# Loads of a vision block's head split over two engines' queues, with the embedding weights in one transfer

## The chip, the cores and the metric

One Trainium2 chip. The kernel runs on 8 cores at once, each on its own 8 of 64 images, with no exchange between cores. The time is the device time of the slowest core, in microseconds (us).

## What is computed

The reference is one block of a vision model: patch embedding, a mixing layer in the manner of RWKV, and a feed-forward layer whose operands are quantized to FP4 values and back. Cut to what matters:

```python
patches = patchify(x, 16)                                   # 64 x 36 x 768
h = concat([cls, patches @ W.T + b]) + pos_enc              # 64 x 37 x 256

xt = layernorm(layernorm(h), ln_w, ln_b); x_prev = shift(xt)   # the second is the mixing layer's own
K, V = (xt * m + x_prev * (1 - m)) @ W.T                    # m, W of each
R = sigmoid((xt * mr + x_prev * (1 - mr)) @ Wr.T)
S = scan(S * sigmoid(time_decay) + K)
h = h + layernorm(h) + (R * (S * exp(time_first) + K) * V) @ Wo.T

fp4(x): scale = max|x| over blocks of 16 / 6; round x / scale to the FP4 grid; times scale
u = fp4(layernorm(h)); hid = silu(u @ fp4(w_gate).T) * (u @ fp4(w_up).T)
h = h + fp4(hid) @ fp4(w_down).T
```

## The kernel before

Each core holds 296 tokens (8 images of 37) in three tiles of 111, 111 and 74 tokens. All data of a core fits in SBUF, so every tensor is loaded once, at the start. There are no loops over stages: each engine has a list of small steps, written out by hand, which it runs in that order; semaphores join the lists. A step that has to wait stops everything behind it on its engine.

**Loads.** All but one are issued by SyncE (lines 294 to 305), in this order: gate and up part 0 (384 KB), embedding half 0 (384 KB), patches 0 (333 KB), embedding half 1 (384 KB), the positions `pos` and `pos_b` (128 KB each), part 1 (384 KB), patches 1 (333 KB), patches 2 (222 KB), parts 2 and 3 (384 and 256 KB), the mixing weights `att_t` (1,024 KB), the down weights `dn_nat` (704 KB). Then SyncE waits for results and stores them. ScalarE issues one load, the small vectors `vec` (7 KB, line 440, called at 600), before its other steps. Each load has its own semaphore; the two halves of the embedding weights have one each (line 231).

**The embedding.** `embed(j)` (line 1036) waits for patches j; for tile 0 it waits at chunk 0 for weight half 0 and at chunk 3 for half 1 (lines 1042, 1043). Six products of 128 features accumulate (line 1045; each fp32 matmul leaves two records), and a seventh adds the positions (line 1049), after GpSimd has added `pos` and `pos_b` (`positions`, line 354). Before it, `warm` (line 1032) keeps TensorE busy with products of the identity.

**VectorE** begins (lines 868 to 884) with block maxima, scales and inverses of gate and up part 0 (`block_max(0)`, line 707, to `scaled(0)`, line 726), `magic(0)` (line 734) and `round_by_m(0)` (line 317); then `block_max(1)`, `embed_stats(0)` (line 769), `block_scale(1)`, `embed_mean(0)`, `block_inverse(1)`, `embed_variances(0)` (line 782) and `scaled(1)` (line 726), and goes on through part 2 and 3, the other embedding tiles, mixing and feed-forward.

**GpSimd** (lines 389 to 394): constants, `positions` (line 356), `back_by_m(0)` (line 323) and `dequant(0)` (line 329) on part 0, and then `ln1_small(0)`, the small layernorm steps of tile 0.

**ScalarE** (lines 600 to 610): the load, `negative_identity`, `decay_tables`, `first_factors` (each with a function table loaded ahead of it), `magnitude(0)` and `magnitude(1)` (line 529), `norm(0)`, the copies of the first weight part, `residual(0)`, and `scale_weights(2)` (line 489), the first user of the mixing weights.

Of the kernel before, what the change touches and what calls it, by code (L numbers as in the profile page):

```python
# [31 lines left out]
FC = FEAT // P  # L32
# [27 lines left out]
W_PARTS = [(0, 3), (6, 9), (3, 6), (9, NU)]  # L60
# [41 lines left out]
def bank_of(*job):  # L102

    order, pool = (A_ORDER, A_BANKS) if job in A_ORDER else (B_ORDER, B_BANKS)
    n = order.index(job)
    return pool[n % len(pool)], n // len(pool)
# [36 lines left out]
def build(nc, patches, w_embed, vectors, w_mix, pos_enc, pos_add, w_gate_up, w_down, out):  # L143
# [3 lines left out]
    with ctx:  # L147
        def sb(name, shape, dt=F32):
            return ctx.enter_context(nc.sbuf_tensor(name, shape, dt))

        def sem(name):
            return ctx.enter_context(nc.semaphore(name))
# [16 lines left out]
        gu_nat = sb("gu_nat", [P, NU, C])  # L169
        dn_nat = sb("dn_nat", [P, KC, INNER])  # L170
        w_t = sb("w_t", [P, FC, C])
        att_t = sb("att_t", [P, 4, KC, C])
# [55 lines left out]
        s_const = sem("constants_made")  # L228
        s_par = sem("positions_loaded")
        s_pos = sem("positions_added")  # L230
        s_w = [sem(f"embed_weight_loaded{i}") for i in range(2)]
        s_att = sem("mixing_weights_loaded")
        s_gu = [sem(f"gate_up_loaded{i}") for i in range(len(W_PARTS))]
        s_dn = sem("down_loaded")
# [34 lines left out]

        @block.sync  # L270
        def _(sp):
            def load_part(i):
                i0, i1 = W_PARTS[i]
                sp.dma_start(gu_nat[:, i0:i1, :], w_gate_up[:, i0:i1, :]).then_inc(s_gu[i], 16)

            def load_patches(j):
                cols = slice(FC * FIRST[j], FC * (FIRST[j] + COUNT[j]))
                sp.dma_start(patch_t[:, cols], patches[:, cols]).then_inc(s_x[j], 16)

            def load_embed(i):  # L280
                half = slice(i * FC // 2, (i + 1) * FC // 2)
                sp.dma_start(w_t[:, half, :], w_embed[:, half, :]).then_inc(s_w[i], 16)

            def load_positions():
                sp.dma_start(pos[:, :], pos_enc).then_inc(s_par, 16)
                sp.dma_start(pos_b[:, :], pos_add).then_inc(s_par, 16)

            def load_mixing():
                sp.dma_start(att_t[:, :, :, :], w_mix).then_inc(s_att, 16)

            def load_down():
                sp.dma_start(dn_nat[:, :, :], w_down).then_inc(s_dn, 16)

            load_part(0)
            load_embed(0)
            load_patches(0)
            load_embed(1)
            load_positions()
            load_part(1)
            load_patches(1)  # L300
            load_patches(2)
            load_part(2)
            load_part(3)
            load_mixing()
            load_down()
            for j in range(TILES):
                bank, used = bank_of("dn", j)
                sp.wait_ge(free[bank], used + 1)
                for r0, r1 in STORES[j]:
                    sp.dma_start(out_v[FIRST[j] + r0:FIRST[j] + r1, :], res[r0:r1, j, :]).then_inc(s_out, 16)  # L310
            sp.wait_ge(s_out, 16 * sum(len(rows) for rows in STORES))
# [125 lines left out]
        def _(act):  # L437

            def load_vectors():
                act.dma_start(vec[:, :, :], vectors).then_inc(s_vec, 16)  # L440

            def decay_tables():

                act.wait_ge(s_vec, 16)
                act.wait_ge(s_const, CONSTANTS)
                for g in range(len(GROUPS)):
                    grid = decay_t[g][:, :, :].rearrange("p k (i t) -> p k i t", t=T)
                    none = zero[:, 0:WIDTH[g]].rearrange("p (i t) -> p i t", t=T)[:, :, 1:T]
                    for k in range(KC):
                        nc.scalar.activation(grid[:, k, :, 1:T], none, ACT.Sigmoid,  # L450
                                             bias=vec[:, 5, k:k + 1]).then_inc(s_decay, 1)
# [132 lines left out]
            def negative_identity():  # L584
                act.wait_ge(s_const, CONSTANTS)
                nc.scalar.activation(minus[:, :], ident[:, :], ACT.Copy, scale=-1.0).then_inc(s_minus, 1)
# [5 lines left out]
            def down_out(n):  # L592
# [4 lines left out]
                nc.scalar.activation(dn_t[0:rows, c0:c1, :].rearrange("p c n -> p (c n)"),  # L597
                                     banks[bank][0:rows, 0:(c1 - c0) * C], ACT.Copy).then_inc(free[bank], 1)

            load_vectors()  # L600
            negative_identity()
            decay_tables()
            first_factors()
# [412 lines left out]
        def _(pe):  # L1016
            def take(*job):

                bank, used = bank_of(*job)
                if used:  # L1020
                    pe.wait_ge(free[bank], used)
                return banks[bank], full[bank]
# [13 lines left out]
            def embed(j):  # L1036

                n = COUNT[j]
                pe.wait_ge(s_x[j], 16)
                ps, done = take("em", j)  # L1040
                for c in range(FC):
                    if j == 0 and c % (FC // 2) == 0:
                        pe.wait_ge(s_w[2 * c // FC], 16)
                    at = FC * FIRST[j] + c * n
                    nc.tensor.matmul(ps[0:n, 0:C], patch_t[:, at:at + n], w_t[:, c, :], start=(c == 0), stop=False)  # L1045
                if j == 0:
                    pe.wait_ge(s_const, CONSTANTS)
                    pe.wait_ge(s_pos, 1)
                nc.tensor.matmul(ps[0:n, 0:C], ident[0:n, 0:n], pos[0:n, :], start=False, stop=True).then_inc(done, 1)
# [157 lines left out]

            warm()
            embed(0)
            embed(1)  # L1210
            turn_weights(0)
            embed(2)
            turn_z(0)
            leave_rest(0, 0)
# [110 lines left out]
```

## Time and profile before

| | us |
|---|---|
| time before, median of 3 runs | 79.75 (79.42 to 80.1) |
| the profiled execution's own time | 79.76 |
| its span, slowest core (6) | 77.7 |
| spans of the 8 cores | 76.2 to 77.7 |
| busy in the span: TensorE / VectorE / ScalarE / GpSimd | 62.9 / 59.0 / 44.0 / 45.8 |
| loads: bytes read, queue of SyncE | 5.18 MB in about 21 us |

The span runs from the first to the last instruction of a core; the time also holds what lies around it. The page divides the span into 40 equal slices (here 1.94 us each) and gives the busy share of each engine in tenths. A row of the timeline gives the start and the duration of a group of instructions, the engine, the line, what it writes and reads, and in brackets how long the engine stood idle before it and what ended that. Engines are PE (TensorE), PEld (its weight load), DVE (VectorE), ACT (ScalarE), POOL (GpSimd), SPq (SyncE's issues). The landing of a load shows where an instruction waits for it, or as time from issue to landing.

### The profile page before, as it was taken

How to read it: one execution, taken by the hardware profiler on the slowest of the kernel's cores; microseconds unless marked ns; L12 is line 12 of the kernel's file. 1: busy time of each engine (PE TensorE's matmuls, PEld its weight loads, DVE VectorE, ACT ScalarE, POOL GpSimd, SP SyncE). 2: the span in 40 equal slices, each digit the busy share in tenths (PEclk: the TensorE clock that was granted, in tenths of full speed). 3: DMA queues.
4: the chain of work that ended last, by engine and by line, in shares of the span. 5: the costliest groups of instructions: out<-in, count | busy, mean ns of one | idle time of the engine just before them, and what ended most of it. 6: DMA issues, size and time to landing. Idle time of an engine off the chain costs nothing. (4 is left out here: it accounts for less than half of the span.)

```text
span 77.7 us, 1174 instructions; the slowest of 8 cores (76.2 to 77.7 us)
## 1 busy us (share of the span) xinstructions
PE 62.9 (81%) x332; PEld 50.4 (65%) x332; DVE 59.0 (76%) x158; ACT 44.0 (57%) x128; POOL 45.8 (59%) x82
## 2 busy tenths in 40 slices
PE   0990399999994925899987399799999999999930
PEld 0980377788693914898887297678878578555510
DVE  0085604199999999999999979679999999996020
ACT  4999000019969690485992897996865654333200
POOL 6100049562899998076358699922858998984000
PEclk9999999999999999759999999999999999999996
DMA  0969999998100000000000000000000000020201
GB/s 11 292 153 245 273 318 326 361 315 297 75 0 0 13 0 0 0 8 0 0 0 0 0 0 0 0 0 8 0 0 0 0 0 0 0 59 0 59 0 39
DMA packets 2405, 5.54 MB, mean 71 GB/s; under 512 B 440, under 2 KB 1120, under 8 KB 2272
## 3 DMA queue, kind: packets, MB, share of 16 engines
q1 hardware_dynamic: 2256, 5.47, 23.8%
q8 instruction: 2, 0.03, 0.2%
q10 hardware_dynamic: 144, 0.01, 0.1%
q14 instruction: 3, 0.02, 0.1%
HBM read 5.18 MB, written 0.30 MB: 71 GB/s over the span
## 5 line engine op out<-in xcount | busy, mean ns | idle before, releaser
L1045 PE MATMUL bank<-w_t,patch_t 128*111 128x256 f32 (+1 forms) x36 | 11.0, 468 | 3.2 <-DMA patch_t<-in_patches 3.2
L1138 PE MATMUL bank<-gu_t,x_dqt 128*111 128x512 f32 (+3 forms) x54 | 12.8, 383 | 0.0
L1045 PEld LDWEIGHTS bank<-w_t,patch_t 128*111 128x111 f32 (+1 forms) x36 | 7.5, 212 | 5.9 <-DMA patch_t<-in_patches 3.5
L1138 PEld LDWEIGHTS bank<-gu_t,x_dqt 128*111 128x111 f32 (+1 forms) x54 | 8.4, 164 | 2.3
L1168 PE MATMUL bank<-dn_t,h_dqt 128*111 128x256 f32 (+3 forms) x36 | 9.1, 386 | 0.0
L707 DVE TENSOR_REDUCE bank<-gu_nat 128x48 f32<-128x768 f32 (+1 forms) x4 | 3.5, 890 | 7.0 <-DMA gu_nat<-in_w_gate_up 7.0
L529 ACT ACTIVATE q_abs<-gu_nat 128x768 bf16<-128x768 f32 (+1 forms) x4 | 3.2, 794 | 9.8 <-DVE gu_nat L726 9.8
L1084 PE MATMUL bank<-mixed,att_t 128*128 128x111 f32 (+1 forms) x32 | 5.6, 323 | 3.0 <-DVE mixed L793 2.0
L734 DVE TENSOR_SCALAR q_abs<-q_abs 111x256 bf16<-111x256 bf16 (+5 forms) x15 | 6.9, 459 | 1.2 <-ACT q_abs L529 0.9
L1030 PE MATMUL bank<-ident 128*128 128x128 f32 x30 | 5.7, 360 | 2.0 <-POOL cst L344 2.0
L1084 PEld LDWEIGHTS bank<-mixed,att_t 128*128 128x128 f32 x32 | 4.9, 205 | 3.4 <-issue 3.3
L793 DVE SCALAR_TENSOR_TENSOR mixed<-xt,one_minus,mixed 128x108 f32<-128x108 f32 (+1 forms) x8 | 6.7, 882 | 0.0
L1168 PEld LDWEIGHTS bank<-dn_t,h_dqt 128*111 128x111 f32 (+3 forms) x36 | 5.3, 164 | 2.1 <-issue 1.1
L1030 PEld LDWEIGHTS bank<-ident 128*128 128x128 f32 x30 | 5.2, 266 | 2.0 <-POOL cst L344 2.0
L329 POOL TENSOR_TENSOR hid<-hid,q_scale 111x256 f32<-111x256 f32 (+3 forms) x9 | 5.5, 620 | 1.7 <-DVE hid L753 1.0
L329 POOL TENSOR_TENSOR gu_nat<-gu_nat,q_scale 128x768 f32<-128x768 f32 (+1 forms) x4 | 5.5, 1385 | 1.0 <-DVE gu_nat L323 0.9
L356 POOL TENSOR_TENSOR pos<-pos,pos_b 128x256 f32<-128x256 f32 x1 | 0.7, 722 | 8.5 <-DMA pos_b<-in_pos_add 8.5
L529 ACT ACTIVATE q_abs<-hid 111x256 bf16<-111x256 f32 (+3 forms) x9 | 3.5, 398 | 3.8 <-DVE hid L726 3.8
L720 DVE RECIPROCAL bank<-q_scale 111x16 f32<-111x16 f32 (+6 forms) x18 | 5.4, 306 | 0.2
L317 POOL TENSOR_TENSOR gu_nat<-gu_nat,q_abs 128x768 f32<-128x768 f32 (+1 forms) x3 | 4.4, 1480 | 1.8 <-DVE q_abs L734 1.8
L317 POOL TENSOR_TENSOR dn_nat<-dn_nat,q_abs 128x704 f32<-128x704 f32 x2 | 3.3, 1638 | 3.3 <-DVE q_abs L734 3.3
L317 POOL TENSOR_TENSOR hid<-hid,q_abs 111x256 f32<-111x256 f32 (+2 forms) x7 | 4.8, 696 | 0.5 <-DVE q_abs L734 0.2
(107 smaller groups left out, 160.4 us busy)
## 6 DMA issues: line engine op xcount, KB each, us to landing
gu_nat<-in_w_gate_up SPq DMA_DIRECT2D x3, 384.0 KB, 8.4
att_t<-in_w_mix SPq DMA_DIRECT2D x1, 1024.0 KB, 11.6
w_t<-in_w_embed SPq DMA_DIRECT2D x2, 384.0 KB, 6.8
dn_nat<-in_w_down SPq DMA_DIRECT2D x1, 704.0 KB, 12.6
patch_t<-in_patches SPq DMA_DIRECT2D x2, 333.0 KB, 7.9
gu_nat<-in_w_gate_up SPq DMA_DIRECT2D x1, 256.0 KB, 9.2
patch_t<-in_patches SPq DMA_DIRECT2D x1, 222.0 KB, 8.5
out<-res SPq DMA_DIRECT2D x2, 96.0 KB
```

The source lines that it names most:

```text
L317: engine.tensor_tensor(v, v, q_abs[u][0:n, :], ALU.add).then_inc(s_q[u], 1)
L329: engine.tensor_tensor(blocks(v), blocks(v), q_scale[u][0:n, :].unsqueeze(2).broadcast_to([n, nb, BLK]), ALU.mult).then_inc(s_q[u], 1)
L529: nc.scalar.activation(q_abs[u][0:n, :], value[u], ACT.Abs, scale=MAGIC).then_inc(s_q[u], 1)
L707: nc.vector.tensor_reduce(q_max[u][0:n, :], blocks(value[u]), AX.X, ALU.max, apply_absolute_value=True).then_inc(s_q[u], 1)
L720: nc.vector.reciprocal(q_inv[u][0:n, :], q_scale[u][0:n, :]).then_inc(s_q[u], 1)
L734: nc.vector.tensor_scalar(q_abs[u][0:n, :], q_abs[u][0:n, :], 1.5 * MAGIC, None, ALU.max).then_inc(s_q[u], 1)
L793: nc.vector.scalar_tensor_tensor(own, prev, one_minus[:, m, k:k + 1], own, ALU.mult, ALU.add).then_inc(s_mixed, 1)
L1030: nc.tensor.matmul(banks[bank][:, 0:P], ident[:, :], ident[:, :], start=True, stop=True)
L1045: nc.tensor.matmul(ps[0:n, 0:C], patch_t[:, at:at + n], w_t[:, c, :], start=(c == 0), stop=False)
L1084: last = nc.tensor.matmul(ps[:, d * w:(d + 1) * w], att_t[:, m, k, d * P:(d + 1) * P], mixed[:, m, k, lo:hi], start=(k == 0), stop=(k == K ...
L1138: last = nc.tensor.matmul(ps[0:n, 0:2 * cn], x_dqt[a][:, j, k, 0:n], gu_t[w][:, k, 2 * c0:2 * (c0 + cn)], start=(k == a == w == 0), stop=( ...
L1168: last = nc.tensor.matmul(ps[0:n, 0:C], h_dqt[0:rows, j, c, 0:n], dn_t[0:rows, c, :], start=(c == 0), stop=(c == IC - 1))
```

## The change

SyncE now issues seven loads: the embedding weights as one transfer of 768 KB, patches 0, both positions, patches 1 and 2, and the down weights. ScalarE issues six, ahead of its other steps: gate and up part 0, the vectors, parts 1, 2 and 3, and the mixing weights. The embedding weights have one semaphore, and `embed(0)` waits for it once, before its first product. Nothing else differs: same bytes, same arithmetic, same order of all other steps.

```diff
-        s_w = [sem(f"embed_weight_loaded{i}") for i in range(2)]
+        s_w = sem("embed_weight_loaded")
@@ block.sync
-            def load_embed(i):
-                half = slice(i * FC // 2, (i + 1) * FC // 2)
-                sp.dma_start(w_t[:, half, :], w_embed[:, half, :]).then_inc(s_w[i], 16)
+            def load_embed():
+                sp.dma_start(w_t[:, :, :], w_embed).then_inc(s_w, 16)
...
-            load_part(0)
-            load_embed(0)
+            load_embed()
             load_patches(0)
-            load_embed(1)
             load_positions()
-            load_part(1)
             load_patches(1)
             load_patches(2)
-            load_part(2)
-            load_part(3)
-            load_mixing()
             load_down()
@@ block.scalar
+            def load_part(i):
+                i0, i1 = W_PARTS[i]
+                act.dma_start(gu_nat[:, i0:i1, :], w_gate_up[:, i0:i1, :]).then_inc(s_gu[i], 16)
+
+            def load_mixing():
+                act.dma_start(att_t[:, :, :, :], w_mix).then_inc(s_att, 16)
...
+            load_part(0)
             load_vectors()
+            load_part(1)
+            load_part(2)
+            load_part(3)
+            load_mixing()
             negative_identity()
@@ embed(j)
-                    if j == 0 and c % (FC // 2) == 0:
-                        pe.wait_ge(s_w[2 * c // FC], 16)
+                    if j == 0 and c == 0:
+                        pe.wait_ge(s_w, 16)
```

## Rows read from the trace of the kernel before

**Rows 1.** The page: VectorE's busy share in 40 slices, in tenths.

```profile
DVE  0085604199999999999999979679999999996020
```

**Rows 2.** Spans of three cores, with their granted TensorE clock.

```profile
core 3: 76.2 us, clock 0.955
...
core 5: 77.2 us, clock 0.956
core 6: 77.7 us, clock 0.969
```

**Rows 3.** Timeline of core 6, the head: start, duration, engine, line, operation, idle before.

```profile
2.14 0.43 SPq L282 DMA_DIRECT2D w_t<-in_w_embed  x1
...
3.58 0.74 SPq L274 DMA_DIRECT2D gu_nat<-in_w_gate_up  x1
...
4.12 0.96 DVE L707 TENSOR_REDUCE bank<-gu_nat 128x48 f32<-128x768 f32 x1 [4.12 <-DMA gu_nat<-in_w_gate_up]
...
8.11 0.96 DVE L317 TENSOR_TENSOR gu_nat<-gu_nat,q_abs 128x768 f32<-128x768 f32 x1
...
8.96 5.46 PE L1045 MATMUL bank<-w_t,patch_t 128*111 128x256 f32 x12 [3.18 <-DMA patch_t<-in_patches]
10.72 0.72 POOL L356 TENSOR_TENSOR pos<-pos,pos_b 128x256 f32<-128x256 f32 x1 [8.54 <-DMA pos_b<-in_pos_add]
...
11.97 0.96 DVE L707 TENSOR_REDUCE bank<-gu_nat 128x48 f32<-128x768 f32 x1 [2.90 <-DMA gu_nat<-in_w_gate_up]
```

**Rows 4.** Timeline of core 6, from the embedding to `scaled(1)`.

```profile
14.96 2.75 PE L1045 MATMUL bank<-w_t,patch_t 128*111 128x256 f32 x12
15.17 0.43 DVE L769 BATCH_NORM_STATS2 stats<-bank 111x6 f32<-111x256 f32 x1 [2.24 <-PE bank L1049]
...
16.11 0.15 DVE L782 SCALAR_TENSOR_TENSOR var<-cst,mv 111x2 f32<-111x2 f32 x1
16.23 0.95 DVE L726 SCALAR_TENSOR_TENSOR gu_nat<-gu_nat,bank 128x768 f32<-128x768 f32 x1
```

**Rows 5.** Timeline of core 5, the same stretch.

```profile
10.44 1.55 PE L1045 MATMUL bank<-w_t,patch_t 128*111 128x256 f32 x6 [0.48 <-DMA w_t<-in_w_embed]
11.89 0.72 POOL L356 TENSOR_TENSOR pos<-pos,pos_b 128x256 f32<-128x256 f32 x1 [9.71 <-DMA pos_b<-in_pos_add]
...
13.89 2.84 PE L1045 MATMUL bank<-w_t,patch_t 128*111 128x256 f32 x12 [0.47 <-DMA patch_t<-in_patches]
14.30 1.50 POOL L329 TENSOR_TENSOR gu_nat<-gu_nat,q_scale 128x768 f32<-128x768 f32 x1
14.54 1.27 DVE L782 SCALAR_TENSOR_TENSOR var<-cst,mv 111x2 f32<-111x2 f32 x1
15.73 0.94 DVE L726 SCALAR_TENSOR_TENSOR gu_nat<-gu_nat,bank 128x768 f32<-128x768 f32 x1
```

**Rows 6.** Timeline of core 3, the start of the embedding and `scaled(1)`.

```profile
8.68 4.25 PE L1045 MATMUL bank<-w_t,patch_t 128*111 128x256 f32 x12 [2.90 <-DMA patch_t<-in_patches]
...
14.68 0.94 DVE L726 SCALAR_TENSOR_TENSOR gu_nat<-gu_nat,bank 128x768 f32<-128x768 f32 x1
```

**Rows 7.** Stretches of core 6: length, busy time per engine, clock, DMA share, GB/s.

```profile
0.00:4.00 4.00, 2.00 (x9) 2.00 (x10) 0.00 (x0) 2.83 (x3) 1.41 (x22) 1.00 0.63 150
4.00:9.00 5.00, 1.82 (x10) 1.53 (x8) 3.86 (x7) 3.65 (x8) 0.00 (x0) 1.00 0.88 218
14.00:16.00 2.00, 2.00 (x8) 1.56 (x8) 0.83 (x5) 0.00 (x0) 0.71 (x2) 1.00 1.17 374
30.00:42.00 12.00, 10.97 (x62) 10.18 (x61) 11.93 (x23) 7.75 (x20) 6.32 (x6) 0.86 0.00 1
```

**Rows 8.** The embedding weights on core 6: landing of the two halves, half 1 last.

```profile
DMA to landing us min/median/max: 5.8/6.8/7.7
```

**Rows 9.** Timeline of core 6, ScalarE: `magnitude(0)` and the first use of the mixing weights.

```profile
6.84 0.84 ACT L529 ACTIVATE q_abs<-gu_nat 128x768 bf16<-128x768 f32 x1
...
19.82 0.54 ACT L489 ACTIVATE own_w<-att_t,vec 128x256 f32<-128x256 f32 x1
```

More of the change, by code:

```diff
@@ L271, in _ @@
         def _(sp):
-            def load_part(i):
-                i0, i1 = W_PARTS[i]
-                sp.dma_start(gu_nat[:, i0:i1, :], w_gate_up[:, i0:i1, :]).then_inc(s_gu[i], 16)
             def load_patches(j):
@@ L286, in load_positions @@
                 sp.dma_start(pos_b[:, :], pos_add).then_inc(s_par, 16)
-            def load_mixing():
-                sp.dma_start(att_t[:, :, :, :], w_mix).then_inc(s_att, 16)
             def load_down():
                 sp.dma_start(dn_nat[:, :, :], w_down).then_inc(s_dn, 16)
-            load_part(0)
-            load_embed(0)
+            load_embed()
             load_patches(0)
-            load_embed(1)
             load_positions()
-            load_part(1)
             load_patches(1)
             load_patches(2)
-            load_part(2)
-            load_part(3)
-            load_mixing()
             load_down()
```

## The prediction

> **What bounds the kernel now.** I read the 40 slices of the page first, for the stages: VectorE (DVE) is idle for much of the first eight and then runs at nine tenths or more almost to the end [rows 1]. So there is a head, in which data arrives, and a long body in which VectorE works in a fixed order. Next I asked what joins the two, by comparing cores, since all of them run the same program and differ only in when things landed. The point to watch is the start of `scaled(1)`, VectorE's line 726 on the second part of the gate and up weights; I call it M. On core 3 M is 14.68, on core 5 15.73, on core 6 16.23 [rows 4 to 6], and their spans are 76.2, 77.2 and 77.7 [rows 2]. The differences are 61.52, 61.47 and 61.47: whatever moves M moves the end by the same amount. VectorE has no slack behind M (11.93 of 12 us busy from 30 to 42 [rows 7]). So the question is only what the change does to M on the slowest core.
>
> Two chains end in M, and the later one counts.
> - The embedding. On core 6, `embed(0)` begins at 8.96, when the first patches land, and takes 5.46 for its 12 records; the positions' matmul of line 1049 follows, and VectorE's statistics begin at 15.17, 6.21 after the start. M follows 1.06 later [rows 3, 4]. The same work on the next tile runs in 2.75 (line 1045 at 14.96), half the time: the first group runs at the lower of TensorE's two clocks (1.2 GHz), the second at 2.4, although the granted clock reads 1.00 throughout; it comes after 3.18 us of idling [rows 3]. On core 3 the first group took 4.25, from 8.68, and there M is 6.00 after its start [rows 6]; on core 6 it is 7.27.
> - The positions. On core 5, GpSimd's line 356 begins at 11.89, when `pos_b` lands; `back_by_m(0)` and `dequant(0)` follow, and end at 14.30 + 1.50 = 15.80. VectorE's line 782, 0.15 on core 6, takes 1.27 here and ends with GpSimd's `dequant(0)`; M is at 15.73, 3.84 after `pos_b` [rows 4, 5]. VectorE evidently can't get through while GpSimd runs that instruction.
> On core 6 the second chain would give 10.72 + 3.84 = 14.56 [rows 3], so the embedding decides there, by 1.67.
>
> **The bytes.** All loads on one queue land nearly in the order of issue. On core 6: gate and up part 0 (384 KB) at 4.12; with embedding half 0 and patches 0 (1,101 KB) at 8.96; with half 1 (1,485 KB) at 2.14 + 7.7 = 9.84, on core 5 at 10.44; with both positions (1,741 KB) at 10.72 and 11.89; with part 1 (2,125 KB) at 11.97 [rows 3, 5, 8].
>
> **The change, part by part.**
> 1. One wait and one transfer for `w_t`. `embed(0)` can't start on half of the weights any more. Ahead of it SyncE's queue holds 768 + 333 = 1,101 KB, as many as before. But the same 16 DMA engines now serve ScalarE's queue too. If the queues take turns transfer by transfer, gate and up part 0 goes by meanwhile, and `embed(0)` starts when exactly those four loads have landed that before ended with half 1: 9.84 on core 6, 10.44 on core 5. If they take turns row by row (6 KB rows against 3 KB), weights and part 0 are through at 1,152 KB and patches 0 takes some 350 KB of part 1 along: about 1,835 KB, between `pos_b` and part 1: 10.72 + 94/384 x 1.25 = 11.0 on core 6, 12.1 on core 5. If ScalarE's queue takes nothing: 8.96. I take 10.1, the middle of 9.84 and 10.44. Ends: 8.96 and 11.0 (and 12.1 for the unluckiest core).
> 2. TensorE's clock. The warming matmuls still end at about 5.8, so TensorE idles over 4 us instead of 3.18, and after 3.18 it was already at the lower clock. The start to M takes 6.00 to 7.27 [rows 4, 6]. The slowest of eight cores sets the time, so I take 7.27. M = 10.1 + 7.27 = 17.4, against 16.23: **+1.15 us**. With 6.00 it would be -0.1.
> 3. Positions. `pos_b` now has 1,357 KB of SyncE's ahead or in it instead of 1,741, and, by turns, parts 0, 1 and the vectors with it (2,132 KB): about where part 1 landed before, 11.97. Plus 3.84: M at 15.8, and 17.0 if it comes at 1.17 later, as `pos_b` does on core 5. Hidden by step 2, with 0.4 to spare at the least.
> 4. ScalarE's start. It issues five more DMAs before its first activation: one of SyncE's took 0.43 early on and 0.74 at 3.58 [rows 3], so 2.2 to 3.7 us more. Behind them queue, in order, `negative_identity`, `decay_tables`, `first_factors` and `magnitude(0)`, which starts at 6.84 [rows 9] with no slack on its own engine. It then starts at 9.0 to 10.5. VectorE's `magic(0)` and `round_by_m(0)` wait for it; they ended 2.23 later (8.11 + 0.96 = 9.07), now at 11.3 to 12.8. Their cover is the wait for part 1 that ends at 11.97 now [rows 3] and for the embedding after it. GpSimd's `back_by_m(0)` would start at 12.8 at the latest, and 3.84 less the addition's own 0.72 is 3.1: M at 15.9, hidden. If part 0 lands only with the weights (1,152 KB, 9.1), the same sum is 9.1 + (9.07 - 4.12) = 14.05, + 3.1 = 17.2: nearly as late as step 2 alone.
> 5. SyncE issues six loads fewer, five moved and one merged. No load shown was held up by its issue (landing comes over 5 us behind it), and the stores are issued only at the end. Nothing gained.
> 6. Patches 1 and 2, mixing weights, down weights. Core 5's `embed(1)` already waited until 13.89 for patches 1 [rows 5]. By turns they now have some 3.1 MB ahead, about 15; `embed(1)` needs them at 10.1 + 6.2 = 16.3. The mixing weights have the same 4.3 MB ahead as now, and ScalarE's line 489 starts at 19.82 [rows 9], later by M's shift. Nothing, with about 1 us of cover.
>
> Sum: the profiled execution took 79.76, its span 77.7, so 2.06 lie outside; the median shown is 79.75, so nothing is to be carried over. 77.7 + 1.15 + 2.06 = **80.9 us**.
>
> Whether a second queue adds bandwidth is what could upset step 1. From 4 to 9 us the engines moved 218 GB/s at a share of 0.88, from 14 to 16 us 374 at 1.17 [rows 7], so the head doesn't reach what they can do. The Trainium skill ("DMA: Bandwidth & Descriptors", Issuing engines are not separate DMA queues) says that transfers issued by different engines run on the same 16 DMA engines and interleave, saving issue time only. By that the sum stays 80.9; by the later row's rate it would be about 79 (below). The rows can't decide between them.
>
> The same page (Queues, rings and completion order) lets each DMA engine take turns between queues by packet, and its section SWDGE vs HWDGE vs iDMA has packets of preferably 4,096 bytes at most: by that turns would be short, and the start nearer 11.0, 81.8 us by the sum. No trace here shows two loaded queues.
>
> **The rivals.**
> - *Two queues fill the engines* (the other sign; 17%). For it: the 218 GB/s, room that a second queue could fill, and rows of 6 KB. By 9 us 0.60 + 1.09 = 1.69 MB had moved when the first 1.1 MB had landed [rows 7]; half 1 makes it 2.07 MB. From 0.60 MB at 4 us at 374 GB/s that is 7.9; M = 7.9 + 7.27 = 15.2, 78.7 us. Against it: a share of 0.88 leaves the engines only an eighth of idle time; the rest would have to come from packets that pass faster, though more wait at once. It decides if patches 0 and weights land before 8.1 on the slowest core (8.96 would be a tie).
> - *Hidden* (23%). Start at 8.9 to 9.4 because SyncE's queue gets more than an even share and its first issue goes out 0.47 earlier, or no core has the long slow stretch of core 6. 79.3 to 80.3 us.
> - *Row by row* (25%). Start at 11.0, perhaps 12.1 on a core: M 18.3 to 19.4; 81.8 to 82.9 us.
> - *ScalarE's late start* (5%). Part 0 late on the second queue, the GpSimd chain sets M at 17.2 although the embedding doesn't: 80.7 us, and more if issues on ScalarE cost over 0.75 each.
> - The forecast, 80.4 to 81.4 us: 30%.
>
> **How the numbers follow.** About 1% is what a measurement of this kernel can tell from no change: 78.95 to 80.55. Faster: most of the first rival, 0.15. Same: the second, and a little of the first, the fourth and the forecast, 0.27. Slower: 0.58. The range leaves out most of the first rival and the worst core of the third: 78.9 to 82.4. If it is slower at all, 80.5 to 82.4.
>
> **What the profile after would show.** `embed(0)` starting at about 10.1 on the slowest core, in one run of 12 slow records; statistics at 16.3; M at 17.4; span minus M still 61.5. `magnitude(0)` at 9.0 to 10.5; `pos_b` in use at about 12 to 12.7. A rate above 300 GB/s between 4 and 8 us would mean that the first rival is right; M long after the statistics, with a stretched line 782, that GpSimd's chain decides; a start past 10.8, turns by row. The forecast fails too if behind M something new waits, such as `embed(1)` for patches 1 or ScalarE for the mixing weights: then span minus M exceeds 61.5.

## The result, and the profile after

The changed kernel takes 84.01 us (median of 7 runs, 82.5 to 84.7) against 79.58 for the kernel before in the same runs. The ratio is 1.0406, with a 95% interval of 1.0354 to 1.0458: slower, as forecast, but by about three times the forecast 1.4%, and outside the range. The ratios of this document leave out disturbed runs, over 1.5% above the fastest of the same kernel; the execution profiled below (84.01) is one of them, and in the undisturbed ones (82.5 to 83.4) the slowest core's span was 80.5 to 81.4 us instead of 81.9.

First the page of the slowest core, 3: VectorE's slices, the DMA engines' share and rate, and the two load queues (q1 is SyncE's, q10 ScalarE's).

```profile
DVE  0000524499999999999999997778999999996120
...
DMA  0898999996000000000000000000000000010101
GB/s 4 217 258 239 259 314 310 322 303 279 22 0 0 0 8 4 0 0 8 0 0 0 0 0 0 0 0 8 0 0 0 0 0 0 0 44 12 56 0 37
...
q1 hardware_dynamic: 1392, 2.98, 12.0%
q10 hardware_dynamic: 864, 2.50, 10.4%
```

VectorE's body is as before [rows 1], but some two slices later. The loads end in the eleventh slice again, though a slice is 2.05 us now instead of 1.94: nothing was moved sooner. Stretches of core 3, with the columns of [rows 7]:

```profile
0.00:4.00 4.00, 2.00 (x9) 2.00 (x10) 0.00 (x0) 0.00 (x0) 1.41 (x22) 1.00 0.42 105
4.00:9.00 5.00, 1.78 (x9) 1.49 (x7) 0.64 (x1) 2.88 (x3) 0.00 (x0) 1.00 0.94 252
...
14.00:16.00 2.00, 2.00 (x6) 1.42 (x5) 0.60 (x2) 1.32 (x3) 0.35 (x1) 1.00 1.04 335
```

By 9 us 0.42 + 1.26 = 1.68 MB had moved, against 1.69 before. That is so on the slow cores 0, 3, 5 and 7 (179 to 187 GB/s over the first 9 us; 180 to 195 on all cores before). On cores 1, 2, 4 and 6 it was 212 to 224, so there the second queue did bring some early bandwidth, but it doesn't last: over the first 20 us all cores have 251 to 259 GB/s, and 256 to 259 before.

Then the timeline of core 3 from the first wait to M, the start of `scaled(1)` (line 724 now; VectorE's line numbers are two lower than before, ScalarE's seven, and those of GpSimd and of `round_by_m` fourteen):

```profile
4.84 1.28 ACT L579 ACT_TABLE_LOAD   x1 [4.84 <-issue]
...
8.36 0.96 DVE L705 TENSOR_REDUCE bank<-gu_nat 128x48 f32<-128x768 f32 x1 [8.36 <-DMA gu_nat<-in_w_gate_up]
...
11.75 1.33 ACT L443 ACTIVATE decay_t<-zero,vec 128x108 f32<-128x108 f32 x4 [4.01 <-DMA vec<-in_vectors]
11.76 0.17 DVE L760 TENSOR_SCALAR one_minus<-vec 128x6 f32<-128x6 f32 x1 [2.19 <-DMA vec<-in_vectors]
...
12.03 5.46 PE L1043 MATMUL bank<-w_t,patch_t 128*111 128x256 f32 x12 [6.25 <-DMA patch_t<-in_patches]
...
14.51 0.83 ACT L522 ACTIVATE q_abs<-gu_nat 128x768 bf16<-128x768 f32 x1
...
15.65 0.72 POOL L342 TENSOR_TENSOR pos<-pos,pos_b 128x256 f32<-128x256 f32 x1 [13.47 <-DMA pos_b<-in_pos_add]
15.76 1.43 DVE L303 TENSOR_TENSOR gu_nat<-gu_nat,q_abs 128x768 f32<-128x768 f32 x1
...
17.27 1.65 POOL L309 TENSOR_TENSOR gu_nat<-q_abs,gu_nat 128x768 f32<-128x768 bf16 x1 [0.89 <-DVE gu_nat L303]
...
18.23 0.43 DVE L767 BATCH_NORM_STATS2 stats<-bank 111x6 f32<-111x256 f32 x1 [0.17 <-PE bank L1047]
...
19.00 1.50 POOL L315 TENSOR_TENSOR gu_nat<-gu_nat,q_scale 128x768 f32<-128x768 f32 x1
19.18 1.33 DVE L780 SCALAR_TENSOR_TENSOR var<-cst,mv 111x2 f32<-111x2 f32 x1
20.43 0.94 DVE L724 SCALAR_TENSOR_TENSOR gu_nat<-gu_nat,bank 128x768 f32<-128x768 f32 x1
```

The spans of the slowest core and of the quickest:

```profile
core 3: 81.9 us, clock 0.958
core 4: 77.7 us, clock 0.978
```

M went from 16.23 to 20.43, and the slowest span from 77.7 to 81.9 [rows 2, 4]: 4.2 us each, and span minus M is still 61.5. So everything was lost ahead of M on this core. Three chains arrive there at nearly the same time on core 3. The embedding starts at 12.03, and its statistics would allow 18.23 + 1.06 = 19.29. The positions land at 15.65 and allow 15.65 + 3.84 = 19.49. ScalarE's `magnitude(0)` begins at 14.51, so `round_by_m(0)` ends at 17.19, GpSimd starts `back_by_m(0)` only then (17.27), and line 780 is stretched to 20.51 by `dequant(0)`: this one decides, with 20.43. What held `magnitude(0)` is in the brackets: the 7 KB of small vectors land at 11.75, 3.4 us behind part 0 which was issued ahead of them. `magnitude(0)` starts 2.75 us after them, and so it does on all eight cores; ScalarE had idled 4.01 us for them, so its five more issues cost nothing. Core 7 is as slow (81.9), and there the same wait reaches M through VectorE's own list, with no idle time from `round_by_m(0)` on (the positions, in at 16.00, would allow 19.84 there, just as late):

```profile
12.46 1.33 ACT L443 ACTIVATE decay_t<-zero,vec 128x108 f32<-128x108 f32 x4 [4.65 <-DMA vec<-in_vectors]
...
15.21 0.83 ACT L522 ACTIVATE q_abs<-gu_nat 128x768 bf16<-128x768 f32 x1
...
16.98 0.96 DVE L303 TENSOR_TENSOR gu_nat<-gu_nat,q_abs 128x768 f32<-128x768 f32 x1
17.86 0.95 DVE L705 TENSOR_REDUCE bank<-gu_nat 128x48 f32<-128x768 f32 x1
...
18.72 0.42 DVE L767 BATCH_NORM_STATS2 stats<-bank 111x6 f32<-111x256 f32 x1
...
19.78 0.95 DVE L724 SCALAR_TENSOR_TENSOR gu_nat<-gu_nat,bank 128x768 f32<-128x768 f32 x1
```

On the quickest core, 4, the three are all early, and it takes 77.7 us, no more than the slowest core before.

### The profile page after: what moved, and what is told of

The parts are those of the page before. It is cut to its first block and busy times, and to the rows that moved or that the text cites. A ratio compares the mean times of both kernels' runs of the same rounds, so it can differ in the third digit from the quotient of the medians.

```text
span 81.9 us, 1173 instructions; the slowest of 8 cores (77.7 to 81.9 us)
## 1 busy us (share of the span) xinstructions
PE 63.2 (77%) x332; PEld 50.9 (62%) x332; DVE 59.4 (72%) x158; ACT 43.7 (53%) x128; POOL 45.9 (56%) x82
## 3 DMA queue, kind: packets, MB, share of 16 engines
q10 hardware_dynamic: 864, 2.50, 10.3%
## 5 line engine op out<-in xcount | busy, mean ns | idle before, releaser
L1043 PE MATMUL bank<-w_t,patch_t 128*111 128x256 f32 (+1 forms) x36 | 10.3, 447 | 7.0 <-DMA patch_t<-in_patches 7.0
L1136 PE MATMUL bank<-gu_t,x_dqt 128*111 128x512 f32 (+3 forms) x54 | 12.8, 382 | 0.0
L732 DVE TENSOR_SCALAR q_abs<-q_abs 111x256 bf16<-111x256 bf16 (+5 forms) x15 | 7.4, 493 | 2.4 <-ACT q_abs L522 2.2
L1082 PE MATMUL bank<-mixed,att_t 128*128 128x111 f32 (+1 forms) x32 | 6.3, 350 | 2.4 <-DVE mixed L791 2.0
L1082 PEld LDWEIGHTS bank<-mixed,att_t 128*128 128x128 f32 x32 | 5.5, 230 | 2.9 <-issue 2.8
L547 ACT ACTIVATE silu<-bank 111x256 f32<-111x256 f32 (+3 forms) x9 | 3.2, 360 | 2.7 <-PE bank L1136 2.7
## 6 DMA issues: line engine op xcount, KB each, us to landing
dn_nat<-in_w_down SPq DMA_DIRECT2D x1, 704.0 KB, 17.9
```

The lines of the kernel that those rows point to most:

```text
L732: nc.vector.tensor_scalar(q_abs[u][0:n, :], q_abs[u][0:n, :], 1.5 * MAGIC, None, ALU.max).then_inc(s_q[u], 1)
L1082: last = nc.tensor.matmul(ps[:, d * w:(d + 1) * w], att_t[:, m, k, d * P:(d + 1) * P], mixed[:, m, k, lo:hi], start=(k == 0), stop=(k == K ...
L1136: last = nc.tensor.matmul(ps[0:n, 0:2 * cn], x_dqt[a][:, j, k, 0:n], gu_t[w][:, k, 2 * c0:2 * (c0 + cn)], start=(k == a == w == 0), stop=( ...
```

## The experiments

The theory after the result (A): the engines take turns between the two queues row by row, so a load's landing is set by the row sizes of what runs beside it; what was lost is the order of arrival. Rivals: the merge of the embedding weights costs most (B); ScalarE's late start, or the late vectors, cost most (V); a second queue costs something in itself.

**The merge alone.**

```diff
-            load_embed(0)
+            load_embed()          # 768 KB, one semaphore; the rest as before
             load_patches(0)
-            load_embed(1)
```

> Only the merge: all loads stay on SyncE's queue in the order of before, but the embedding weights go as one transfer of 768 KB in the place of half 0, with one wait. Theory A (the time is lost because two queues share the engines): embed(0) starts when 1,485 KB have landed, 9.8 to 10.4 instead of 8.4 to 9.0, no change elsewhere; M about 16.9 on the slowest core, 80.2 to 80.7 us. Rival B (the merge itself is what costs most): above 82 us.

Measured: 81.59 us against 80.16, ratio 1.0161 [1.0075, 1.0246]. Timeline of its slowest core, 7:

```profile
10.78 5.46 PE L1043 MATMUL bank<-w_t,patch_t 128*111 128x256 f32 x12 [4.99 <-DMA patch_t<-in_patches]
...
17.07 0.43 DVE L767 BATCH_NORM_STATS2 stats<-bank 111x6 f32<-111x256 f32 x1 [3.32 <-PE bank L1047]
...
18.14 0.95 DVE L724 SCALAR_TENSOR_TENSOR gu_nat<-gu_nat,bank 128x768 f32<-128x768 f32 x1
```

The embedding starts at 10.2 to 10.8 on the eight cores, and M follows 7.36 later on this one. So on one queue the merge costs 1.6% (0.75 to 2.5% by the interval): less than half of what the change costs, and short of the 82 us that B asked for. The start came about 0.4 us later than I had expected, and the time lies above the expected 80.2 to 80.7.

**The second queue alone.** The changed kernel with the embedding weights in halves:

```diff
-            load_embed()
+            load_embed(0)
             load_patches(0)
+            load_embed(1)         # two semaphores and two waits again
             load_positions()
```

> Only the second queue: the changed kernel, with the embedding weights in two transfers again (half 0, patches 0, half 1 on SyncE's queue) and a wait for each. If the engines take turns row by row, rows of 3 KB against 3 KB give part 0 of gate and up an even share: part 0 lands earlier than in the changed kernel (6.8 to 8.6), by 1 us or so, and the embedding starts on half 0 and patches 0 at about 1.4 MB, 9.5 to 10.5. Theory A: still slow, 82 to 83.5 us. Rival B: back to 80 us.

Measured: 86.74 us, ratio 1.084 [1.0755, 1.0925]: far worse than either, which neither theory had said. Its core 7:

```profile
8.48 5.79 PE L1045 MATMUL bank<-w_t,patch_t 128*111 128x256 f32 x12 [2.70 <-DMA patch_t<-in_patches]
...
16.58 0.72 POOL L344 TENSOR_TENSOR pos<-pos,pos_b 128x256 f32<-128x256 f32 x1 [14.40 <-DMA pos_b<-in_pos_add]
...
19.51 2.05 PE L1045 MATMUL bank<-w_t,patch_t 128*111 128x256 f32 x4 [1.40 <-DMA patch_t<-in_patches]
20.42 0.94 DVE L726 SCALAR_TENSOR_TENSOR gu_nat<-gu_nat,bank 128x768 f32<-128x768 f32 x1
```

The embedding starts early, as the theory says (8.5 to 10.5). But the positions land at 15.7 to 16.7, so M is 20.42 = 16.58 + 3.84; and patches 1 land at about 19.5 on this core, so behind M `embed(1)` waits as well: span minus M grows from 61.5 to 62.2 to 64.5. The wait is not the whole of it: after it the 12 records of `embed(1)` take 4.5 to 5.5 us instead of 2.75. I had forgotten to take the theory on to the later loads. A load here is 128 rows, whatever their size (the page counts 864 packets for the six loads of q10, 144 each: the 128 rows and 16 more, one for each DMA engine's signal that its share has landed), so each engine has 8 of them, and row by row two transfers that stand beside each other end together. From this follows what must have passed before a load is through:

| kernel | pairs beside each other (SyncE / ScalarE) | patches 0, KB | `embed(0)` starts, mean of 8 cores | `pos_b`, KB | line 356 starts, mean |
|---|---|---|---|---|---|
| before | one queue | 1,101 | 8.7 | 1,741 | 11.2 |
| merge alone | one queue | 1,485 | 10.4 | 1,741 | 11.7 |
| changed | weights/part 0, patches 0/vectors, `pos`/part 1, `pos_b`/part 2 | 1,492 | 11.0 | 2,516 | 14.5 |
| second queue alone | half 0/part 0, patches 0/vectors, half 1/part 1, `pos`/part 2, `pos_b`/part 3 | 1,108 | 9.7 | 2,772 | 16.3 |

The table's KB are worked out, the starts are read from the traces. One rising line fits both columns to within 0.9 us, though a second queue adds 0.6 to 1.0 us at equal bytes at the start. The trace of the changed kernel also holds the start of every row, and shows the turns themselves. On core 3, 38 rows of the embedding weights (6 KB) had started by 4 us and 94 by 6 us, and 61 and 116 rows of part 0 (3 KB): 56 against 55 in between. By 7.5 us it was 45 rows of patches 0 (2.6 KB) and 58 of the vectors (56 bytes). The vectors land 0.2 to 1.7 us before patches 0 on every core.

So the merge, which costs on one queue, pays on two: its rows of 6 KB carry twice the bytes per turn. It brings 8.4% down to 4.1%.

**One size changed**, to test this: in the changed kernel the same 768 KB as two adjacent transfers with rows of 3 KB.

```diff
-            load_embed()
+            load_embed(0)
+            load_embed(1)
             load_patches(0)
```

> The changed kernel with one size changed: the embedding weights go as two transfers of 3 KB rows, one right behind the other, in the place of the one of 6 KB rows. Row by row: part 0 of gate and up now ends with half 0 (768 KB) instead of with the whole (1,152 KB), so VectorE starts on it about 1 us earlier (5 to 7.5); the vectors end with half 1; patches 0 then share with part 1 and land only after 1.85 MB: embed(0) on patches 0 starts at 11.5 to 13.5 instead of 9.6 to 12.8, and pos_b still later, 14.5 to 17: 84.5 to 86 us. Transfer by transfer (or shares by bytes): no change of the embedding's start, 83 us.

Measured: 86.45 us, ratio 1.0751 [1.0691, 1.0812]. Its core 7:

```profile
6.76 0.96 DVE L707 TENSOR_REDUCE bank<-gu_nat 128x48 f32<-128x768 f32 x1 [6.76 <-DMA gu_nat<-in_w_gate_up]
...
14.16 4.37 PE L1045 MATMUL bank<-w_t,patch_t 128*111 128x256 f32 x12 [8.38 <-DMA patch_t<-in_patches]
...
17.30 0.72 POOL L344 TENSOR_TENSOR pos<-pos,pos_b 128x256 f32<-128x256 f32 x1 [15.12 <-DMA pos_b<-in_pos_add]
```

Part 0 lands earlier (5.2 to 7.8, against 6.8 to 8.6 in the changed kernel), patches 0 later (12.5 to 14.2, mean 13.3 for 1,876 KB), `pos_b` at 16.4 to 17.6: all three moved the way that was expected, though patches 0 up to 0.7 us and `pos_b` up to 0.6 us beyond the ranges, and 86.45 lies above 84.5 to 86. Bytes, queues and order are those of the changed kernel; what differs is one row size, and with it one transfer and its issue more. Turns of whole transfers would bring part 0 earlier too, but leave patches 0 where they were (1,492 KB); shares by bytes would change nothing.

**The 8 KB rows taken away** from the second queue alone:

```diff
 ScalarE: load_part(3)
-         load_mixing()
 SyncE:   load_patches(2)
+         load_mixing()
          load_down()
```

> The second queue alone (halves of the embedding weights as before), but with the mixing weights, rows of 8 KB, back on SyncE's queue ahead of the down weights. Row by row: nothing changes up to pos_b (16.0 to 16.7, M 19.6 to 20.5), but patches 1 then have no 8 KB rows beside them and land near 3.1 MB, at 16 to 17 instead of 17.9 to 20.2: embed(1) starts 3 us earlier, span minus M falls from 62.2 - 64.5 to 61.5: 84 to 84.6 us instead of 86.7. If it is the number of transfers or bytes in flight that matters: no such step.

Measured: 83.88 us, ratio 1.0459 [1.041, 1.0509]. Core 1:

```profile
16.81 0.72 POOL L348 TENSOR_TENSOR pos<-pos,pos_b 128x256 f32<-128x256 f32 x1 [14.63 <-DMA pos_b<-in_pos_add]
...
18.17 2.75 PE L1045 MATMUL bank<-w_t,patch_t 128*111 128x256 f32 x12
```

The positions are as late as before on this core (14.3 to 16.8 over the cores, some earlier than I said), but `embed(1)` waits for nothing and span minus M is 61.4 to 62.1 on all cores: of the 2.9 us between this and the second queue alone, 2.5 show in the slowest core's span (84.6 and 82.1), and all of that behind M (M is 20.55 and 20.66): this is what the mixing weights' rows beside patches 1 cost.

**The vectors first**, to test V:

```diff
 ScalarE:
-            load_part(0)
             load_vectors()
+            load_part(0)
```

> The changed kernel with load_vectors before load_part(0) on ScalarE's queue. Theory A1 (the 7 KB of small vectors, behind part 0, hold up ScalarE's decay tables and VectorE's others(), and with them magnitude(0), round_by_m(0) and GpSimd's chain): the vectors land below 6, magnitude(0) starts at 9.5 to 11 instead of 11.3 to 15.2, and M falls on the slowest cores by 0.5 to 1 us, until the embedding or pos_b holds it: 82.5 to 83.3 us against 83.0 (fast runs). Rival C (the late embedding and pos_b alone set M): no change.

Measured: 83.51 us, ratio 1.0379 [1.0307, 1.0452], no gain that the interval shows. `magnitude(0)` did not start at 9.5 to 11 but at 12.0 to 14.7, since now part 0, behind the vectors, landed at 9.3 to 12.0 instead of 6.8 to 8.6: the 8 tiny rows per engine take the turns beside the embedding weights' rows, and part 0 gets those beside patches 0; it lands within 0.7 us of them on every core. The wait moved from one load to the next.

**The vectors not awaited.** ScalarE runs `magnitude(0)` before `decay_tables` and `first_factors`, VectorE `others()` behind `round_by_m(0)`:

```diff
 ScalarE:    negative_identity()
+            magnitude(0)
             decay_tables()
             first_factors()
-            magnitude(0)
 VectorE:    block_scale(0)
-            others()
             block_inverse(0)
...
             round_by_m(0)
+            others()
```

> The changed kernel with the small vectors taken off the way to round_by_m(0): ScalarE runs magnitude(0) before decay_tables and first_factors, VectorE runs others() after round_by_m(0). Theory V (row by row, the 8 rows of 56 bytes per DMA engine each let a row of patches 0 pass, so the vectors land with patches 0, and this feeds the GpSimd chain late): round_by_m(0) ends before 12.5, and M is the later of statistics + 1.06 and pos_b + 3.84 on every core; by those sums from the changed kernel's trace M would be 19.8 instead of 20.4 on the slowest core: 82.3 to 83.0 us, against 83.0 for the fast runs of the changed kernel. Rival P (pos_b and the embedding are late anyway): under 0.3 us gained.

Measured: 83.24 us, ratio 1.0369 [1.0314, 1.0423]; the intervals of this and of the changed kernel overlap, and the mean M of the eight cores is 18.5 in both. `magnitude(0)` comes at 9.2 to 11.5, and the slowest M is 19.71, on core 1, whose positions start at 15.87: 15.87 + 3.84 again; the longest span is that of core 6, with M at 17.10 and 64.5 behind it: `embed(1)` waits 2.46 us for patches 1, and its records then take 4.49. The rival fits: with the positions and the embedding late, taking this chain off is worth 0.3 us at most, and that is within the noise.

**The vectors late on one queue.** The kernel before, the vectors issued by SyncE behind patches 0:

```diff
 SyncE:      load_patches(0)
+            load_vectors()
             load_embed(1)
 ScalarE:
-            load_vectors()
```

> The kernel before, with the small vectors issued by SyncE behind patches 0 instead of by ScalarE: nothing else moves, no second queue. They land with or just behind patches 0, at about 9.0 to 9.5 instead of 3.5. Theory V: VectorE's others() and ScalarE's decay_tables wait for them, magnitude(0) starts 2.8 us later, at about 11.8 to 12.3, round_by_m(0) ends at about 14.2, and GpSimd's chain puts M at about 17.3: 80.7 to 81.2 us. Rival: the wait is hidden by the embedding, within 0.3 us of the kernel before.

Measured: 81.47 us, ratio 1.0146 [1.005, 1.0241]. `magnitude(0)` at 11.2 to 13.0, the latest M 17.05. Alone, then, the late vectors cost some 1.5% (0.5 to 2.4% by the interval), not all of it ahead of M: on cores 0 and 7 span minus M is 63.7 and 63.5. In the changed kernel the same wait lies beside two others.

**Only part 0 and the vectors on ScalarE's queue**, parts 1 to 3 and the mixing weights back on SyncE's, in their old order.

> ScalarE issues only part 0 and the vectors; everything else is on SyncE's queue, the embedding weights in one transfer, then patches 0, positions, part 1 and on in the order of before. Row by row, part 0 ends with the weights at 1,152 KB, the vectors with patches 0 at 1,492 KB, and pos_b has 1,750 KB ahead or in it, as before: 11.0 to 12.0. So compared with the changed kernel (pos_b at 12.8 to 16.0) GpSimd's positions come 2 to 3 us earlier, embed(0) starts at 9.8 to 11. Theory (it is the positions that a shared queue starves): about as the merge alone, M 18.1, 81.5 us, plus 0.5 for the late vectors. Rival (any second queue with early traffic is as bad): 83 us or more.

Measured: 82.75 us, ratio 1.0396 [1.0343, 1.0449]. The positions are back at 10.3 to 13.3, and the embedding starts at 9.3 to 12.1, as the row sizes say. But the ratio is that of the changed kernel. The mean M did fall, from 18.5 to 17.4, but not on the slowest core, 5: there the vectors land at 12.2, `magnitude(0)` begins at 14.97, and VectorE's list behind it sets M at 19.02, with the embedding (start 12.06) close behind. The time lies between the theory's 82.0 and the rival's 83, so it does not clear a second queue as such.

**The rest of ScalarE's loads later**: in the changed kernel, parts 1 to 3 and the mixing weights issued behind `first_factors`.

> The changed kernel, but ScalarE issues parts 1 to 3 and the mixing weights only after first_factors, so that SyncE's queue shares the engines with part 0 and the vectors alone at first. Theory A: embed(0) starts at 9 to 10, pos_b lands before 12.5, M about 17 to 17.5: 80.5 to 81.5 us. Rival C' (ScalarE's late start is what costs): ScalarE starts its table loads 2 to 3 us earlier here, and the gain would be there even if the embedding's start did not move.

Measured: 83.68 us, ratio 1.0399 [1.0323, 1.0476]. The positions come at 11.0 to 12.6, the embedding starts at 9.4 to 11.8, but `block_max(1)` only at 16.5 to 17.9, waiting for part 1, which was issued only after the vectors had landed, and M is 18.4 to 20.3. `magnitude(0)` came at 12.3 to 14.8, again 2.75 to 3.3 us after the vectors: the earlier start of ScalarE gained nothing. Again one chain was eased and another bound.

**What the kernel before leaves unused.** The two chains of the prediction suggest edits to it: more warming products for TensorE's clock, and GpSimd working on part 0 while it would wait for `pos_b`.

```diff
-WARM = 8
+WARM = 22
```

> The kernel before with 22 instead of 8 warming products, and nothing else. The 12 records of embed(0) take 2.75 us on every core, so the embedding no longer decides anywhere; what is left is pos_b + 3.84: M 14.5 to 15.8, the slowest core 0.4 to 0.5 us earlier than before: 79.2 to 79.4 us.

Measured: 80.11 us against 80.29, ratio 0.9905 [0.9841, 0.9968]. The first group takes 2.75 to 2.93 us on the cores where it runs in one piece, and the latest M is 15.86 instead of 16.23.

```diff
-            positions()
             back_by_m(0)
             dequant(0)
+            positions()           # with WARM = 22
```

> The kernel before with two edits that its two chains into M suggest: 22 instead of 8 warming products, so that TensorE is at the higher clock when embed(0) begins (12 records in 2.8 us instead of 4.2 to 5.5), and GpSimd runs back_by_m(0) and dequant(0) before positions, while it would wait for pos_b. Embedding: statistics at 13.0 to 13.5, GpSimd's chain off M; what is left is part 1's landing (12.0 to 13.0) plus block_max(1) and the statistics: M 14.3 to 15.2, 78.3 to 79.0 us. If warming doesn't hold the clock, M falls only on the cores that GpSimd's chain held, and the slowest core, which the embedding holds, stays: 79.5 us.

Measured: 79.32 us against 79.73, ratio 0.9941 [0.9918, 0.9965], M 15.0 to 15.5 on seven cores and 16.8 on one where part 0 was late. M was expected at 14.3 to 15.2 and the time at 78.3 to 79.0, so both fell short.

```diff
-            positions()
             back_by_m(0)
+            positions()           # with WARM = 22
             dequant(0)
```

> As e8 (22 warming products, GpSimd's order changed), but GpSimd adds the positions between back_by_m(0) and dequant(0), so that the addition comes as soon as pos_b has landed (10.6 to 11.9) instead of at 12.4 or later. The statistics then wait for part 1 and block_max(1) alone, 12.8 to 13.8, and dequant(0) ends by 14.2: M 14.2 to 14.9, against 15.0 to 15.5 in e8: 78.3 to 78.9 us.

Measured: 79.21 us against 80.29, ratio 0.9864 [0.982, 0.9908]: 1.4% faster than the kernel before. M is 14.4 to 15.1 on all cores, about as expected, but the time is above the expected 78.3 to 78.9, since on the slowest core, 4, 62.4 lie behind an M of 14.74. `embed(1)` waits 1.03 us for patches 1 there; whether that is the cause was not tested, for core 0 waits 1.38 us and has 61.4:

```profile
9.21 2.84 PE L1045 MATMUL bank<-w_t,patch_t 128*111 128x256 f32 x12
...
11.81 0.72 POOL L356 TENSOR_TENSOR pos<-pos,pos_b 128x256 f32<-128x256 f32 x1 [0.81 <-DMA pos_b<-in_pos_add]
...
14.37 1.98 PE L1045 MATMUL bank<-w_t,patch_t 128*111 128x256 f32 x8 [1.03 <-DMA patch_t<-in_patches]
...
14.74 0.95 DVE L726 SCALAR_TENSOR_TENSOR gu_nat<-gu_nat,bank 128x768 f32<-128x768 f32 x1
```

The 12 records take 2.84 us, where the kernel before needed up to 5.46: the higher clock, bought with 14 products that compute nothing.

## Why the prediction was wrong

- *M sets the end, span minus M is 61.5*: right. It had been read from three cores; of the other five, core 0 has 61.9 in the same trace. In the changed kernel it held on five cores of eight. On cores 2 and 6 it was 62.6 and 62.2, with a wait of `embed(1)` of 1.5 and 1.6 us for patches 1 that step 6 had costed at nothing; on core 7 it was 62.1 without such a wait, which stays unexplained.
- *Step 1, the start of the embedding*: the forecast 10.1 is about what the merge gives on one queue (mean 10.4); with two queues it was 9.6 to 12.8, mean 11.0. The term was mis-sized by taking a middle where the slowest core counts: on cores 3 and 7 it was 12.03 and 12.76. The bytes of "transfer by transfer" for patches 0 (1,485 KB) were right by chance. The rule row by row holds and gives 1,492 KB, but I worked it wrong, to 1,835: I let patches 0 stand beside part 1, and forgot that the vectors, 7 KB, stand between with 8 rows per engine like any other load.
- *Step 2, the clock*: right on the lower clock. All first groups took 4.8 to 5.5 us, and the longest 5.46; warm they take 2.75 to 3.0.
- *Step 3, the positions*: the step that failed most. It took the turns to be of whole transfers and so 2,132 KB ahead of `pos_b`; they are of rows, and it is 2,516 KB. Forecast about 12.0, measured 12.8 to 16.0. With 3.84 behind it this alone puts M at 19.5 to 19.8 on the slowest cores, 2 us above the forecast 17.4; it was held to be hidden.
- *Step 4, ScalarE's start*: the issues cost what was said (first table load at 4.84 instead of the 1.15 or so of before, and 3.99 on core 4), and the wait for the vectors hid that. But the vectors' own landing has no term in the sum, although `decay_tables` and `others()` wait for it; `magnitude(0)` came at 11.3 to 15.2, 2.75 us behind the vectors, not at 9.0 to 10.5, and on both slowest cores M hangs on it. This is the second step that failed: a term put at nothing. The last sentence of the step, on part 0 landing late, had the right mechanism for the wrong load.
- *Step 5*: nothing gained, right, though part 0 had landed 3.4 us behind its issue, not over 5.
- *The rivals*: two queues didn't fill the engines on the slow cores (1.68 MB by 9 us against 1.69). The Trainium skill ("DMA: Bandwidth & Descriptors", Issuing engines are not separate DMA queues) says the same, and over 20 us the traces of all cores agree with it (251 to 259 GB/s against 256 to 259). *Row by row* was the one that happened, with GpSimd's and VectorE's work on part 0 late on top, which was the fourth rival's path, but set off by the vectors and not by ScalarE's issues. Its price of 81.8 to 82.9 us holds the 82.8 us that the ratio gives on 79.58, in part by luck: it had only the embedding late, and that chain alone allows M at 19.3 on core 3, not 20.43. The range was cut off below its upper end, at 82.4.
- *The length of a turn*: the Trainium skill ("DMA: Bandwidth & Descriptors", Queues, rings and completion order) gives a turn a whole packet, typically some 9 to 17 descriptors. These runs agree better with turns of one row: with turns of 8 rows or more, a whole transfer's rows on an engine, the adjacent halves would not have moved patches 0 (mean 11.0 to 13.3).

Why are single cores 2 us late, and why do two queues add up to a microsecond at equal bytes? The traces show where, if not why. Each of the 16 DMA engines signals its own share of a load, and the load has landed with the last of them. On core 7 of the changed kernel the vectors' sixteen signals have their median at 8.56, the fifteenth at 10.36 and the last at 12.44; patches 0 have 8.93, 10.61 and 12.72. Core 3 looks the same, with the last of patches 0 at 11.99. With the merge alone, which has the same bytes ahead of patches 0, the median signal over the eight cores is at 9.2 on average and the last at 10.4; in the changed kernel it is 8.8 and 11.0. So with two queues the typical engine finishes earlier and the last one later, and the last one counts. What stays open is why one engine falls behind, and on which cores; so a second queue costs something in itself here, beside the reordering.

## What to carry to other kernels

Loads on one queue arrive nearly in the order in which they were written down, and a tuned order is worth keeping: a second queue added no bytes per second over the whole load here, it reordered them, and it spread the DMA engines further apart. If two queues are needed, pair the transfers off by rows, for those that stand beside each other end together, and keep small loads (rows of 56 bytes or 1 KB) away from large rows. And when several chains meet at one instruction, price all of them for the worst core: easing one or two of the late chains gained nothing beyond the intervals in four runs.

## What the runs showed of the hardware

- Two queues of one core take turns row by row on the DMA engines (56 rows of 6 KB against 55 of 3 KB from 4 to 6 us on core 3); a load of 7 KB with 128 rows landed at 11.75, 3.4 us behind the 384 KB issued ahead of it on its queue.
- A load lands with the last of 16 DMA engines, and one can be far behind: median 8.56, fifteenth 10.36, last 12.44 for the vectors on core 7 of the changed kernel.
- VectorE's line 782 takes 0.15 us, but ends with GpSimd's multiplication when the two meet: up to 1.42 us. `round_by_m(0)` on VectorE (line 317, 303 after) and GpSimd's addition of the positions stretch each other in the same way, and the one that starts second is the longer: VectorE's took 1.43 to 1.48 instead of 0.96 on cores 0, 3 and 4, GpSimd's 1.40 and 1.49 instead of 0.72 on cores 1 and 5 of the changed kernel.
- After 6.25 us of idling behind the warming products TensorE worked at 1.2 GHz on core 3 of the changed kernel (12 records in 5.46 us). With 14 more products the first group took 2.75 to 3.0 us where it ran in one piece, and the time fell by 1% (0.3 to 1.6% by the interval).
